# Splitting H into two fp32r parts for the broadcasting matmuls, and reordering the prologue, in a three-layer CIN kernel

**Profile.** One profiled execution on the slowest core, in us unless ns is written; L12 is line 12 of the kernel. 1 busy time (PEld: TensorE's weight loads), 2 busy tenths in 40 slices (PEclk: granted clock), 3 DMA queues, 4 the chain that ended last, 5 costly groups with the idle time before them and its releaser, 6 DMA issues.

```text
span 1045.6 us, 12245 instructions
## 1 busy us (share of the span) xinstructions
PE 987.4 (94%) x4624; PEld 312.5 (30%) x4624; DVE 691.2 (66%) x719; ACT 167.7 (16%) x262; POOL 699.0 (67%) x198
## 2 busy tenths in 40 slices
PE   3329999999999999999999999999999999999998
PEld 1103333333333333333333333333333333333222
DVE  3306777676677766767776676777667677776664
ACT  1101111111111111111111111111111111111110
POOL 1207766677876667786766768776667877666775
PEclk9999999999999999999999999999999999999999
DMA  7644554455556555555555455455546545544500
GB/s 194 207 142 136 173 189 153 171 176 178 179 161 192 161 159 177 173 188 156 193 171 166 159 186 189 145 190 168 182 147 202 184 132 190 178 165 144 185 1 0
DMA packets 25570, 171.03 MB, mean 164 GB/s; under 512 B 3925, under 2 KB 4799, under 8 KB 17153
## 3 DMA queue, kind: packets, MB, share of 16 engines
q1 hardware_dynamic: 17193, 154.92, 46.2%
q10 hardware_dynamic: 8320, 15.34, 4.9%
HBM read 154.50 MB, written 15.75 MB: 163 GB/s over the span
## 4 chain that ended last, share of the span: by engine, by line
PE 94%; DMA 3%; DVE 1%; SPq 1%; issue 0%; ACTq 0%; DVEq 0%
PE ps L336 66%; PE ps L304 19%; PE ps L282 6%; PE ps L324 3%; DMA h_scratch<-h_sb 2%; DMA x0t_sb<-x0t_dram 1%; PE ps L347 1%; DMA gb_sb<-gw_dram 0%; DVE h_sb L445 0%; SPq L242 0%; DVE w L504 0%; DVE prod L502 0%; SPq L204 0%; SPq L203 0%; SPq L212 0%
## 5 line engine op out<-in xcount | busy, mean ns | idle before, releaser
L336 PE MATMUL ps<-prod,c 128*64 128x512 f32 x3072 | 701.9, 599 | 0.0
L551 POOL TENSOR_TENSOR prod<-hpool,x0rep 128x1536 f32<-128x1536 f32 x96 | 331.7, 3455 | 277.9 <-ACT hpool L404 277.9
L551 POOL TENSOR_TENSOR prod<-hpool,h3rep 128x1536 f32<-128x1536 f32 (+1 forms) x96 | 364.0, 3820 | 58.1 <-ACT hpool L404 58.1
L476 DVE TENSOR_TENSOR prod<-ps,x0rep 128x2048 f32<-128x2048 f32 x192 | 277.2, 1486 | 165.5 <-PE ps L304 165.5
L336 PEld LDWEIGHTS ps<-prod,c 128*64 128x64 f32 x3072 | 203.8, 137 | 460.0 <-issue 460.0
L476 DVE TENSOR_TENSOR prod<-ps,h3rep 128x2048 f32<-128x2048 f32 (+1 forms) x160 | 255.0, 1643 | 32.2 <-PE ps L304 32.2
L404 ACT COPY hpool<-ps 128x512 f32<-128x512 f32 x192 | 112.5, 586 | 742.1 <-PE ps L304 742.1
L304 PE MATMUL ps<-h_sb,sel 39*128 39x512 f32 x768 | 215.1, 637 | 0.0
L445 DVE TENSOR_TENSOR h_sb<-ps,gb_sb 104x256 f32<-104x256 f32 x192 | 69.6, 418 | 127.4 <-PE ps L282 127.4
L282 PE MATMUL ps<-gw_sb,x0t_sb 64*104 64x194 f32 x512 | 62.0, 362 | 47.1 <-DMA x0t_sb<-x0t_dram 36.6
L304 PEld LDWEIGHTS ps<-h_sb,sel 39*128 39x128 f32 x768 | 60.3, 186 | 130.9 <-issue 104.9
(11 more groups left out here) (29 smaller groups left out, 20.7 us busy)
## 6 DMA issues: line engine op xcount, KB each, us to landing
x0rep<-x0p_dram SPq DMA_DIRECT2D x32, 1872.0 KB
h3rep<-h_scratch SPq DMA_DIRECT2D x32, 1872.0 KB
h_scratch<-h_sb ACTq DMA_DIRECT2D x64, 234.0 KB
x0t_sb<-x0t_dram SPq DMA_DIRECT2D x16, 416.0 KB, 3.4
x0rep<-x0p_dram SPq DMA_DIRECT2D x32, 176.0 KB
h3rep<-h_scratch SPq DMA_DIRECT2D x32, 176.0 KB
left_h<-h_scratch SPq DMA_DIRECT2D x32, 96.0 KB
left_x<-h_scratch SPq DMA_DIRECT2D x32, 96.0 KB
```

What stands on the lines that cost most here:

```text
L336: last = nc.tensor.matmul(acc[layer][side * O:(side + 1) * O, :], weights, buf[:, side, i, :], start=(k == 0 and i == 0), stop=(j == J - 1 ...
L476: nc.vector.tensor_tensor(out=prod[:, u % PRODS, side, 0:own, :], in0=h, in1=x_tiles(u)[:, 0:own, side * N:(side + 1) * N], op=ALU.mult).t ...
L551: nc.gpsimd.tensor_tensor(out=prod[:, u % PRODS, 1, own:I, :], in0=h, in1=x_tiles(u)[:, own:I, N:2 * N], op=ALU.mult).then_inc(pool_done, 1)
```

**Timings so far.**

| what | value |
|---|---|
| median of 3 runs | 1047.84 us (1045.71 to 1049.37) |
| profiled execution | 1047.56 us, span 1045.6 us |
| TensorE matmuls busy | 987.4 us, 94% |
| VectorE busy | 691.2 us, 66% |
| GpSimd busy | 699.0 us, 67% |
| ScalarE busy | 167.7 us, 16% |
| granted TensorE clock | 1.0 of full speed |
| DMA | 171.03 MB, mean 164 GB/s |

**Reference program.**

```python
X = X0
pools = []
for gw, gb, cw, cb in layers:                      # three layers
    H = jnp.einsum('bhd,de->bhe', X0, gw) + gb     # 39 x 64 per sample
    Xn = jnp.einsum('bhd,bmd,ohm->bod', H, X, cw) + cb[None, :, None]
    pools.append(Xn.sum(axis=-1))
    X = Xn
rep = jnp.concatenate(pools, axis=-1)
return rep @ fcW.T + fcb
```

**Change tried.** H of layers 1 and 3 (the latter for the folded part) is split in two fp32r tiles: ScalarE copies it into `head`, which rounds it, and GpSimd subtracts that from H into `rest` (VectorE for the first pair). The spread of a unit is now four fp32r matmuls in place of two fp32 ones: the heads of both sides, then the rests, which add to them in PSUM. All waits of a unit's spread stand ahead of its first matmul. In the prologue the first pair runs its units in the order A0, A1, A2, B0, B1, B2, L; the spread starts before the weights are folded; H of the second pair is made within the first pair's units; and the loads, one multiplication of the weight folding (to GpSimd) and the constants are moved.

```diff
+F32R = mybir.dt.float32r
...
 UNITS = (("A", 0), ("A", 1), ("L", None), ("A", 2), ("B", 0), ("B", 1), ("B", 2))
-
-OWN1 = (1, 1, 0, 1, 1, 1, 0)
+FIRST_UNITS = (("A", 0), ("A", 1), ("A", 2), ("B", 0), ("B", 1), ("B", 2), ("L", None))
+
+OWN1 = {("A", 0): 1, ("A", 1): 1, ("A", 2): 1, ("B", 0): 1, ("B", 1): 1, ("B", 2): 0, ("L", None): 0}
 NU = len(UNITS)
-AT_L, END_A, FIRST_B = 2, 3, 4
+AT_L, END_A = 2, 3
 TOTAL = PAIRS * NU
 AHEAD = 2
 PRODS = 3
 HPOOLS = 3
-HBUFS = 3
-ROUND_AT = (0, 2)
+HBUFS = 2
+SPLITS = 3
...
+def rounds_before(u):
+
+    n, k = divmod(u, NU)
+    if n == 0:
+        return {0: [(1, 0)], 1: [(1, 1)], 3: [(2, 0)], 5: [(2, 1)]}.get(k, [])
+    return {0: [(n + 2, 0)], 2: [(n + 2, 1)]}.get(k, []) if n + 2 < PAIRS else []
 
...
-        sel = sb("sel", [ROWS, J, 128])
+        sel = sb("sel", [ROWS, J, 128], F32R)
+        head = sb("head", [ROWS, SPLITS, 2, N], F32R)
+        rest = sb("rest", [ROWS, SPLITS, 2, N], F32R)
...
+        def cp_bank(c):
+            return (ps[:, 4, :], ps[:, 5, :], acc["B"])[c % 3]
...
+        def h_parts(t, m):
+            return t[:, m % SPLITS].rearrange("p l n -> p (l n)")
+
+        def h_whole(m):
+            return h_sb[:, m % HBUFS, 0:2].rearrange("p l b e -> p (l b e)")
+
+        def make_rest(eng, m):
+
+            eng.wait_ge(h_head, m + 1)
+            if m >= SPLITS:
+                eng.wait_ge(spread, 2 * MAIN_COUNT[(m - SPLITS) * NU + NU - 1])
+            eng.tensor_tensor(out=h_parts(rest, m), in0=h_whole(m), in1=h_parts(head, m).bitcast(F32), op=ALU.subtract).then_inc(h_rest, 1)
...
-            sp.dma_start(fc3_sb[:, :], fc3_row[0:1, :].to_broadcast([O, O])).then_inc(small_in, 16)
+            sp.dma_start(fc3_sb[:, :], fc3_row[0:1, :].to_broadcast([O, O])).then_inc(cw3_loaded, 16)
+            sp.dma_start(sel_raw, sel_in[:, :]).then_inc(sel_loaded, 16)
+            load_a(0)
             sp.dma_start(cols_sb[:, :], cols[:, :]).then_inc(small_in, 16)
             sp.dma_start(rows_sb[:, :], rows[:, :]).then_inc(small_in, 16)
             sp.dma_start(cw2_sb, cw2[:, :]).then_inc(cw2_loaded, 16)
-            sp.dma_start(sel.rearrange("p j c -> p (j c)"), sel_in[:, :]).then_inc(sel_loaded, 16)
-            load_a(0)
 
...
+            load_x0t(1)
             sp.wait_ge(h_stored[0], 32)
             sp.wait_ge(ones_stored, 32)
-            sp.wait_ge(left_set, 1)
-            load_left(0)
             load_b(0)
             sp.wait_ge(cp_copied, 5)
             sp.dma_start(cp_dram[:, :], cp_sb).then_inc(cp_stored, 16)
             load_a(1)
-            sp.wait_ge(h_stored[1], 32)
-            load_left(1)
+            sp.wait_ge(left_set, 1)
+            load_left(0)
             sp.wait_ge(cp_stored, 16)
             by_k = cp_dram[0:LAST_K, :].rearrange("(v i) (u c) -> i u v c", i=I, u=U)
             for i in range(I):
@@ -244,8 +275,9 @@
             sp.dma_start(c2[MAIN:128, :, :, :].rearrange("p i j o -> p i (j o)"), by_u).then_inc(c2_loaded, 16)
...
                 if k == 0:
-                    pe.wait_ge(h_taken, 2 * (n + 1))
-                for side in range(2):
-                    if u >= AHEAD:
-                        before = u - AHEAD
-                        if side == 0 or kind(before)[0] == "L":
-                            pe.wait_ge(side0_done, before + 1)
-                        else:
-                            pe.wait_ge(hpool_copied, MAIN_COUNT[before])
-                            if SIDE1_COUNT[before]:
-                                pe.wait_ge(side1_done, SIDE1_COUNT[before])
-                    rows_ = slice(side * SIDE1, side * SIDE1 + F)
-                    nc.tensor.matmul(bank(u, side), sel[rows_, j, :], h_sb[rows_, n % HBUFS, int(layer == "B")].rearrange("p b e -> p (b e)"),
-                                     start=True, stop=True).then_inc(spread, 1)
+                    pe.wait_ge(h_rest, n + 1)
+                if u >= AHEAD:
+                    before = u - AHEAD
+                    pe.wait_ge(side0_done, before + 1)
+                    if kind(before)[0] != "L":
+                        pe.wait_ge(hpool_copied, MAIN_COUNT[before])
+                        if SIDE1_COUNT[before]:
+                            pe.wait_ge(side1_done, SIDE1_COUNT[before])
+                for part, source in enumerate((head, rest)):
+                    for side in range(2):
+                        rows_ = slice(side * SIDE1, side * SIDE1 + F)
+                        last = nc.tensor.matmul(bank(u, side), sel[rows_, j, :], source[rows_, n % SPLITS, int(layer == "B"), :],
+                                                start=(part == 0), stop=(part == 1))
+                        if part == 1:
+                            last.then_inc(spread, 1)
...
+                if layer == "B" and n == 0 and j == 0:
+                    pe.wait_ge(c2_loaded, 96)
+
+                    pe.wait_ge(cp_copied, 5)
+                    pe.wait_ge(w3_steps, 6)
...
-                    to = (ps[:, c, :] if c < 4 else acc["B"])[0:F + 1, 0:cut.stop - cut.start]
-                    nc.tensor.matmul(to, w3[:, 0:F + 1], cw2_sb[:, cut], start=True, stop=True).then_inc(cp_made, 1)
+                    if c >= 3:
+                        pe.wait_ge(cp_copied, c - 2)
+                    nc.tensor.matmul(cp_bank(c)[0:F + 1, 0:cut.stop - cut.start], w3[:, 0:F + 1], cw2_sb[:, cut], start=True, stop=True).then_inc(cp_made, 1)
+                pe.wait_ge(cp_copied, 3)
...
-            for m in range(2):
-                for r in range(2):
-                    make_h(m, r)
-                if m == 0:
-                    make_weights()
-
-            pe.wait_ge(cp_copied, 5)
-            pe.wait_ge(w3_steps, 6)
-            pe.wait_ge(sel_loaded, 16)
+            for r in range(2):
+                make_h(0, r)
+            pe.wait_ge(sel_done, 1)
             for u in range(AHEAD):
                 spread_h(u)
+            make_weights()
             for u in range(TOTAL):
-                n, k = divmod(u, NU)
-                if k in ROUND_AT and n + 2 < PAIRS:
-                    make_h(n + 2, ROUND_AT.index(k))
+                for m, r in rounds_before(u):
+                    make_h(m, r)
                 if u + AHEAD < TOTAL:
                     spread_h(u + AHEAD)
                 contract(u)
...
+            def make_head(m):
+                act.wait_ge(h_taken, 2 * (m + 1))
+                if m >= SPLITS:
+                    act.wait_ge(spread, 2 * MAIN_COUNT[(m - SPLITS) * NU + NU - 1])
+                nc.scalar.copy(h_parts(head, m), h_whole(m)).then_inc(h_head, 1)
...
+            act.wait_ge(sel_loaded, 16)
+            nc.scalar.copy(sel.rearrange("p j c -> p (j c)"), sel_raw).then_inc(sel_done, 1)
+            make_head(0)
             store_h(0)
-            act.wait_ge(small_in, 48)
+            for u in range(AHEAD):
+                copy_h(u)
...
+            make_rest(dve, 0)
...
+            pool.wait_ge(cw3_loaded, 32)
+            by_q = cw3_sb.rearrange("o (h q) -> o h q", q=O)
+            nc.gpsimd.tensor_tensor(out=by_q, in0=by_q, in1=fc3_sb[:, :].unsqueeze(1).to_broadcast([O, F, O]), op=ALU.mult).then_inc(w3_steps, 1)
             for u in range(TOTAL):
                 layer, j = kind(u)
+                for m, r in rounds_before(u - 3) if u >= 3 else ():
+                    if r == 1:
+                        make_rest(pool, m)
                 if layer == "L":
...
```

More of the change, by code:

```diff
@@ L53, in kind @@
 def kind(u):
-    return UNITS[u % NU]
+    return (UNITS if u >= NU else FIRST_UNITS)[u % NU]
+def rounds_before(u):
[3 more added lines that the diff above has]
+    return {0: [(n + 2, 0)], 2: [(n + 2, 1)]}.get(k, []) if n + 2 < PAIRS else []
 def counts(per_unit):
@@ L60, in counts @@
     for u in range(TOTAL):
-        total += per_unit[u % NU]
+        total += per_unit(u)
         out.append(total)
     return out
-SIDE1_COUNT = counts([int(own > 0) for own in OWN1])
-MAIN_COUNT = counts([int(layer != "L") for layer, _ in UNITS])
-LEFT_COUNT = counts([int(layer == "L") for layer, _ in UNITS])
+SIDE1_COUNT = counts(lambda u: int(OWN1[kind(u)] > 0))
+MAIN_COUNT = counts(lambda u: int(kind(u)[0] != "L"))
+LEFT_COUNT = counts(lambda u: int(kind(u)[0] == "L"))
 def cin_kernel(nc, x0t, x0p, gw, c1_in, cw2, cw3, fc3_row, cols, rows, sel_in, h_dram, cp_dram, out):
@@ L109, in cin_kernel @@
         cw2_sb = prod[0:O, 2].rearrange("p s i n -> p (s i n)")[:, 0:F * O]
+        sel_raw = prod[0:ROWS, 2, 1, 2, 0:J * 128]
         cp_sb = h3rep[0:F + 1, 1].rearrange("p i n -> p (i n)")[:, 0:F * O]
@@ L142, in cin_kernel @@
         h_taken = sem("h_taken")
+        sel_done = sem("sel_done")
+        h_head = sem("h_head")
+        h_rest = sem("h_rest")
         spread = sem("spread")
@@ L174, in first_use @@
         def first_use(u):
-            return u % NU in (0, AT_L, FIRST_B)
+            return kind(u)[1] in (0, None)
+        def h_parts(t, m):
[7 more added lines that the diff above has]
```

(98 more changed lines are left out.)

**Outcome.** The edit saved 8.9% of the run time.

The changed kernel took 954.48 us (median of 4 runs, 953.38 to 955.94) against 1048.09 us for the kernel before in the same comparison: a ratio of 0.911, 95% interval 0.9089 to 0.9131. The span went from 1045.6 to 953.4 us, 92.2 us less.

The account below looks back on a forecast made before the run. TensorE was taken to bound the kernel: 1048 - 82 (spreads) + 16 (GpSimd stall) - 20 (prologue) = 962 us, put at 966 for possible extra switching among four matmuls; range 935 to 1005 us, 8 times in 10.

Parts of the forecast that it names:

- That TensorE bounds the kernel: After the prologue TensorE is busy in every slice, so time taken from the spread comes off the end until another engine binds.
- The cost of a record: In the spread: fp32 0.43 us, two per matmul; fp32r 0.21, one per matmul; sides parallel, 0.63 us instead of 1.06.
- 82 us from 192 spreads: On TensorE, each spread was to shorten by 0.43 us, 82 us over 192 spreads.
- 0.5 us of stall per pair: GpSimd's added operation, about 2.5 us between two units of B, was to delay products TensorE wants: 16 us in all.
- 20 us from the prologue: Spreads ahead of weight folding and three A units before c2 is needed were to gain 20 us, limited by loads.
- The other side: In the spread: fp32r records stream 0.43 us and sides run apart, 1.9 us each, about 1190 us; slower had chance 0.05.

**Why the prediction was right, and where its terms were off.**

The time of 954.5 us lies within the range of 935 to 1005 us, 11.5 us under the 966 forecast. The main cause of the faster time is the shorter spread on TensorE, which had no idle time once the prologue was over: with the split taken back alone and the new prologue kept, the kernel took 1016.9 us, so the split gives 62 of the 94 us, the cost of its subtraction on GpSimd included. The new prologue gives the other 31. That the sum came within 11.5 us is partly luck, as its misses cancelled in part: the shorter spreads gave about 73 us (2.24 + 0.14 us in each of 31 pairs) for the 82 forecast, the wait for GpSimd cost 10 for 16, and the prologue gave 31 for 20.

**That TensorE bounds the kernel, so that time off the spread is time off the end.** Right. The spread went from 1.06 to 0.67 us and the pair's period from 30.35 to 28.32 us. VectorE (73% busy) and GpSimd (81%) stay under TensorE (96%), and GpSimd holds it up only once per pair (below).

**The cost of a record: fp32 0.43 us in each of two records, fp32r 0.21 us in one, the two sides at once, 0.63 us in all.** Right to within 0.04 us. While the prologue ran at half rate, ten fp32 records took 8.54 us, 0.85 each, and pairs of fp32r records, one for each side, started 20.10 - 19.67 = 0.43 us apart: half as long for the fp32r one, which at full rate is 0.21 against 0.43. With both sides put in the same rows of the array, the four fp32r records took 1.14 us in place of 0.67 and the kernel 1033.5 us. The Trainium skill (TensorE: Matmul & The Clock Gate, Part 3 and the table of Why this matters for your kernels) says that matmuls of small K whose operands lie in distinct row groups run concurrently; the 0.67 against 1.14 us agrees. The Trainium skill also says (FP8 and Floating Point Precision, TensorE Precision Notes) that true fp32 takes four passes through the array. The records agree with that reading: 0.43 us in each of two records is four times 512 columns at 2.4 GHz, 0.21 us each. By the same reading the split has two passes for a side instead of four.

**82 us from 192 spreads.** Slightly too large: 0.39 us instead of 0.43 in each, and none of it counted in the first pair, whose B units wait for c2 (the folded weights) either way: the second pair started at 74.78 us with the split and at 74.66 without it. In a pair the six spreads fell from 6.26 to 4.02 us without the wait for GpSimd. The group of H ahead of a spread gained another 0.14 us (509.57 - 508.83 = 0.74 us before, 509.69 - 509.09 = 0.60 after), which was not foreseen and was not taken apart. With the 0.34 us of waiting below, that is 2.24 + 0.14 - 0.34 = 2.04 us per pair, against 30.35 - 28.32 = 2.03 measured.

**0.5 us of stall per pair from GpSimd's new operation.** The mechanism was right, the size was 0.34 us. Without the subtraction (2.38 us between two units of B) the kernel took 944.4 us, 10 us less, and TensorE's wait was gone; the forecast had 16.

**20 us from the prologue, thanks to the early spreads and three A units ahead of the first need of c2.** This is the term that was most off, in size and in its main reason. It is 31 us, and about two thirds of it is one moved load. TensorE's order puts H of the third pair ahead of the first contraction, and that H needed the second x0t load, which was issued at the end of the queue at 60.67 us and took 12.1 us: 36.6 us of idle. The kernel before with only this load issued early took 1028.2 us against 1049.2 beside it, 21 us less; the changed kernel with only this load late took 971.5 us, 17 us more. The forecast named the late load among the rows and then gave the credit to the reordering. The remaining 10 us belong to the rest of the reordering, which was not taken apart by a run. By the traces of the fp32 spread with the new prologue and of the kernel before with the load early, about 5 us of it are c2 itself (first needed and there at 58.6 us instead of 63.6), as the queue no longer waits for the stored H of the second pair ahead of it. Most of the rest is unit A2, done ahead of that wait, and less work at the lower clock behind it: the two contractions behind the wait took 8.77 us instead of the usual 7.2, where in the other kernel the first unit took 1.98 us for 1.09, the next spread 2.08 for 1.13 and the next contraction 5.17 for 3.65 (granted clock 0.50 from 63.6 to 70.0 us).

**The other side: fp32r records as long as fp32 ones and the sides parted by the alternation of head and rest, 1190 us.** Neither half occurred. An fp32r record took half the time of an fp32 one, and heads and rests each run with both sides at once, 0.67 us in all instead of 1.9. Nor do waits matter: with the wait for side 1 put back between the two head matmuls the kernel took 953.6 us.

**What to carry to other kernels.**

Where TensorE never idles and a matmul only copies or broadcasts data with a 0/1 matrix, splitting the data into two fp32r parts halves its streaming at the price of one pass each on two other engines; keep matmuls that can run at once in different rows of the array, since here that overlap was worth more than the split (79 against 62 us). Look for a gap in which to place the new elementwise operation: between two products it cost TensorE 10 us in all (another place was not tried). In a prologue, read which load the first idle time ends on and where that load stands in the queue and in the consumer's program order; one moved line gave 21 us in the old prologue and 17 in the new one.

**What the hardware showed that was not expected.**

A satisfied semaphore wait between two matmuls on different rows did not keep them from running at once (953.6 against 954.5 us).

The split's subtraction took 2.38 us on GpSimd in steady state, but 3.46 us on VectorE in the prologue:

```profile
12.00 5.45 POOL L591 TENSOR_TENSOR prod<-prod,fc_sb 64x2496 f32<-64x2496 f32 x1 [7.72 <-DMA fc_sb<-fc_dram]
...
15.08 3.46 DVE L207 TENSOR_TENSOR rest<-h_sb,head 104x1024 fp32r<-104x1024 f32 x1 [1.11 <-ACT head L426]
```

A GpSimd operation on two SBUF inputs overlapped it up to 12.00 + 5.45 = 17.45 us, and the subtraction ended at 15.08 + 3.46 = 18.54 us, 1.09 us later. The same two operations overlap by other amounts in the other runs. With the load of x0t late:

```profile
11.90 5.46 POOL L591 TENSOR_TENSOR prod<-prod,fc_sb 64x2496 f32<-64x2496 f32 x1 [7.62 <-DMA fc_sb<-fc_dram]
14.80 3.65 DVE L207 TENSOR_TENSOR rest<-h_sb,head 104x1024 fp32r<-104x1024 f32 x1 [1.11 <-ACT head L426]
```

With both sides in the same rows of the array:

```profile
11.56 5.45 POOL L591 TENSOR_TENSOR prod<-prod,fc_sb 64x2496 f32<-64x2496 f32 x1 [7.28 <-DMA fc_sb<-fc_dram]
14.86 3.23 DVE L207 TENSOR_TENSOR rest<-h_sb,head 104x1024 fp32r<-104x1024 f32 x1 [1.11 <-ACT head L426]
```

The overlap was 2.56, 2.37 and 2.15 us, the subtraction took 3.65, 3.46 and 3.23, and each time it ended 1.08 to 1.09 us after the GpSimd operation, which took 5.45 or 5.46 us in all three, and 5.45 where no subtraction ran beside it (the fp32 spread with the new prologue). So only one of the two was held up: GpSimd lost nothing, and VectorE's operation looks as if it stood still for the whole overlap. No run has the subtraction on VectorE without such an overlap; about 1.09 us for it alone is an estimate from these rows. The Trainium skill (GPSIMD Engine Reference, Specifications) lists the SBUF interfaces as shared with VectorE, with contention where a VectorE instruction has two SBUF inputs; the rows agree.

A wait in the prologue costs more than its length. In the changed kernel TensorE idled 5.0 us for c2, and the granted clock of the next stretches was 0.50 (58.2 to 61.2 us, the 1.2 GHz level), 0.59 and then 1.00:

```profile
53.30:58.20 4.90, 0.00 (x0) 0.91 0.27 97
58.20:61.20 3.00, 2.92 (x8) 0.50 0.33 90
61.20:64.80 3.60, 3.60 (x12) 0.59 0.88 320
64.80:68.30 3.50, 3.50 (x20) 1.00 0.96 305
```

(stretch, its us, PE busy and records, granted clock, DMA share, GB/s). The two contractions took 10.00 us there, where two take 2 x 3.58 = 7.2 in steady state. In the first 36 us the records are as slow, eight H records in 1.62 us against 0.91 later, although the granted clock is shown as 1.00; there the durations are the better witness.
